# Interleaving a layer's key sums with its hot tiles, one gather step fewer written out, a table kept, and sums made in the result

## The diff under test

Keys are cut into `project` and `collect`, and TensorE does one projection, one hot tile and one sum by turns; three PSUM banks hold projections, a fourth the sums, and hot tiles use the upper half alone. Selections of the first layer have memory of their own and begin at step 4 rather than 11. `FIXED` is 56. The table of the gathers is loaded for the first layer and kept for the two behind. The rows are added in `out` itself, with a bounds check that drops those of padding, and the copy at the end is gone.

```diff
-FIXED = 57
+FIXED = 56
...
-            def tensor(self, pe):
...
+            def project(self, pe, i, k, again):
+
+                pe.wait_ge(self.in_ready, i * U + k + 1)
+                if k >= KB:
+                    pe.wait_ge(self.kv_read, i * U + k - KB + 1)
...
+                for h in range(H2):
+                    pe.matmul(ps[k % KB][:], xs[k][:, h, :], w_kv[:, h, :], start=h == 0, stop=False)
+                pe.matmul(ps[k % KB][:], ones_row[:], b_kv[:], start=False, stop=True).then_inc(self.kv_ready, 1)
+
+            def collect(self, pe, i, k, again, last):
...
+                pe.wait_ge(self.k_done, i * U + k + 1)
+                for g in range(H2):
+                    for term in (k_pos, k_exp):
...
+                        mm = pe.matmul(ps[KB][:, g * (P + 1):(g + 1) * (P + 1)],
...
-            first = 11 if l == 0 else 4
+            first = 4
...
-                            pe.wait_ge(hot_best, n if l else n - 1)
+                            pe.wait_ge(hot_best, n)
...
-                        keys.tensor(pe)
                         pe.wait_ge(low_made, 1)
-                        for i in range(6):
-                            hot_tile(i, i % 3, i > 1, i % 2)
...
+                        def group(i, again, last=False):
+                            for k in range(U):
+                                keys.project(pe, i, k, again)
+                                hot_tile(i * U + k, k % PB, again or k > 0)
+                                keys.collect(pe, i, k, again, last)
...
-                    sp.dma_start(tab[:], table_dram[0]).then_inc(tab_loaded, 16)
-                    sp.dma_start(tiles_of[:], tile_dram[0:1]).then_inc(tab_loaded, 16)
+                    if l == 0:
+                        sp.dma_start(tab[:], table_dram[0]).then_inc(tab_loaded, 16)
+                        sp.dma_start(tiles_of[:], tile_dram[0:1]).then_inc(tab_loaded, 16)
+                    else:
+                        sp.sem_inc(tab_loaded, 32)
...
-                        b = 1 if l else n % 2
+                        b = 1
...
-                                if l == 0 and n == 0:
-                                    dve.wait_ge(keys.kv_used, NT)
                                 pick_rows(n)
...
-                    sp.dma_start(out[0:HALF, :], acc[0:HALF, :]).then_inc(out_stored, 16)
-                    sp.wait_ge(out_stored, 32)
...
-                            acc, bass.IndirectOffsetOnAxis(ap=yid[k][:].bitcast(U32), axis=0), yo[k][:], None,
-                            compute_op=ALU.add).then_inc(added[k], 16)
+                            out, bass.IndirectOffsetOnAxis(ap=yid[k][:].bitcast(U32), axis=0), yo[k][:], None,
+                            bounds_check=N - 1, oob_is_err=False, compute_op=ALU.add).then_inc(added[k], 16)
...
-                    act.dma_start(out[HALF:N, :], acc[HALF:N, :]).then_inc(out_stored, 16)
```

More of the change, by code:

```diff
@@ L104, in build @@
         xb_dram = dram("xb_dram", ((EXPERTS * NT + 1) * P, XROW))
-        acc = dram("acc", (N + 2 * P, D))
         a_rows = [dram(f"a_rows{l}", (ROWS, D)) for l in range(LAYERS)]
@@ L524, in _ @@
                     step(dve.tensor_scalar(steps_f[:], wf[:], 1.0 / (WIN // K), 1.0, ALU.mult, ALU.add))
-                    step(dve.tensor_scalar(after[:], steps_f[:, 0:NW], small[:, 1:2], None, ALU.min))
+                    step(dve.scalar_tensor_tensor(after[:], steps_f[:, 0:NW], small[:, 1:2], steps_f[:, 0:NW], ALU.is_le,
+                                                  ALU.mult))
                     step(dve.tensor_scalar(gone[:], wf[:, 0:NW], float(-HS), 0.0, ALU.add, ALU.max))
@@ L647, in _ @@
                         hold(sp, table_stored, w * 48 + 48)
-                    hold(sp, pads_stored, windows * (2 * 16 * PADS) + 32)
+                    hold(sp, pads_stored, windows * (2 * 16 * PADS) + 16)
                 @block.tensor
@@ L733, in _ @@
                     act.dma_start(xb_dram[EXPERTS * NP:EXPERTS * NP + P, :], pad_row[:, 0, :]).then_inc(pads_stored, 16)
-                    act.dma_start(acc[N:N + 2 * P, :].rearrange("(b p) d -> p b d", b=2), pad_row[:, :, 0:D]
-                                  ).then_inc(pads_stored, 16)
                     windows = act.value_load(nwin[0:1, 0:1], min_val=1, max_val=NW)
@@ L955, in build @@
         hot_rows = q_room[:, 0:HU * D].rearrange("p (u d) -> p u d", u=HU)
-        den = sbr("den", [P, H2, QC])
-        quot = sbr("quot", [P, H2, QC])
+        quot_room = sbr("quot_room", [P, 2 * H2 * QC])
+        den = quot_room[:, 0:H2 * QC].rearrange("p (o q) -> p o q", o=H2)
+        quot = quot_room[:, H2 * QC:2 * H2 * QC].rearrange("p (o q) -> p o q", o=H2)
         def tile_loop(eng, body, last=None):
@@ L1062, in build @@
         vf = [shared_room[:, k * KV + 2 * D:(k + 1) * KV].rearrange("p (g e) -> p g e", g=H2) for k in range(U)]
-        assert U * KV >= 3 * HU * KH * P // 2
         loaded3, loaded_w, neg_made, neg_stored = sem("loaded3"), sem("loaded_w"), sem("neg_made"), sem("neg_stored")
@@ L1213, in build @@
         HK = K // 2
+        KB = 3
         class Keys:
@@ new lines, in project @@
+            def project(self, pe, i, k, again):
+                pe.wait_ge(self.in_ready, i * U + k + 1)
+                if k >= KB:
+                    pe.wait_ge(self.kv_read, i * U + k - KB + 1)
+                elif again:
+                    pe.wait_ge(self.kv_read, (i - 1) * U + max(j for j in range(U) if j % KB == k) + 1)
+                for h in range(H2):
+                    pe.matmul(ps[k % KB][:], xs[k][:, h, :], w_kv[:, h, :], start=h == 0, stop=False)
+                pe.matmul(ps[k % KB][:], ones_row[:], b_kv[:], start=False, stop=True).then_inc(self.kv_ready, 1)
@@ new lines, in collect @@
+            def collect(self, pe, i, k, again, last):
+                rows = LAST if last and k == U - 1 else P
+                pe.wait_ge(self.k_done, i * U + k + 1)
+                for g in range(H2):
+                    for term in (k_pos, k_exp):
+                        first = not again and k == 0 and g == 0 and term is k_pos
+                        mm = pe.matmul(ps[KB][:, g * (P + 1):(g + 1) * (P + 1)],
+                                       term[k][0:rows, g * P:(g + 1) * P], vf[k][0:rows, g, :], start=first,
+                                       stop=last and k == U - 1, skip_group_check=True)
+                mm.then_inc(self.kv_used, 1)
@@ L1261, in kv_body @@
                             act.wait_ge(self.kv_used, (i - 1) * U + k + 1)
[L1262 to L1265, removed]
+                        bank = ps[k % KB]
+                        act.copy(vf[k][:, :, 0:P], bank[:, D:2 * D].rearrange("p (g e) -> p g e", g=H2))
+                        act.activation(k_pos[k][:], bank[:, 0:D], ACT.Relu)
+                        act.activation(k_exp[k][:], bank[:, 0:D], ACT.Relu, scale=-1.0).then_inc(self.kv_read, 1)
                         act.wait_ge(self.kv_read, i * U + k + 1)
@@ L1271, in scalar @@
                 for g in range(H2):
-                    act.copy(ks_col[:, g:g + 1], ps[7][:, g * (P + 1) + P:(g + 1) * (P + 1)]).then_inc(self.ks_read, 1)
+                    act.copy(ks_col[:, g:g + 1], ps[KB][:, g * (P + 1) + P:(g + 1) * (P + 1)]).then_inc(self.ks_read, 1)
                     for q in range(P // DH):
                         head = slice(q * DH, (q + 1) * DH)
-                        act.copy(kv_bd[head, g, head], ps[7][head, g * (P + 1) + q * DH:g * (P + 1) + (q + 1) * DH])
+                        act.copy(kv_bd[head, g, head], ps[KB][head, g * (P + 1) + q * DH:g * (P + 1) + (q + 1) * DH])
                 act.wait_ge(self.ks_read, H2)
@@ L1383, in build @@
             wanted = [sbh(f"wanted{b}", [P, KP * P], F16) for b in range(PB)]
+            pick1 = [sbh(f"pick{b}", [P, HU, KH * P], BF16) for b in range(2)]
             if l == 0:
[L1385 to L1389, removed]
+                pick1.append(quot_room[:, 0:HU * KH * P // 2].bitcast(BF16).rearrange("p (u q) -> p u q", u=HU))
+            pick_of = [n % U % PB if l == 0 else n % PB for n in range(NT)]
             hot_max = sbh("hot_max", [P, D])
@@ L1417, in _ @@
                     if l == 0:
-                        keys.tensor(pe)
                         pe.wait_ge(low_made, 1)
-                        for i in range(6):
-                            hot_tile(i, i % 3, i > 1, i % 2)
[L1422 to L1425, removed]
+                        def group(i, again, last=False):
[3 more added lines that the diff above has]
+                                keys.collect(pe, i, k, again, last)
+                        group(0, False)
+                        with pe.Fori(1, NT // U - 1) as i:
+                            group(i, True)
+                        group(NT // U - 1, True, True)
+                        pe.wait_ge(keys.kv_read, NT)
+                        pe.wait_ge(keys.kv_set, 1)
                     else:
@@ L1522, in pick_rows @@
```

(20 more changed lines are left out.)

## What the kernel has to compute

```python
xn = layernorm(x)                                  # 3125 x 256; 50000 edges
for l in range(3):
    e = relu((xj - xi) @ thetas[l].T + xi @ phis[l].T)      # xi = x[src], xj = x[dst]
    agg = segment_max(e, src, num_segments=N)
    x = relu(batchnorm(agg) * gammas[l] + betas[l])
# attention on xn: q, k = elu(..) + 1;  kv = sum k v;  k_sum = sum k
mix = (q @ kv / (q @ k_sum + 1e-6)) @ wo + bo
x = x0 + gnn + mix
x = x + sum_e weight_e * (gelu(layernorm(x) @ W1[e] + b1[e]) @ W2[e] + b2[e])   # two of eight experts
```

## The kernel as it stood

| | |
|---|---|
| profiled execution, time | 2249.38 us |
| profiled execution, span | 2247.7 us |
| mean granted clock of TensorE | 0.844 |
| PE busy | 1554.8 us (69%) |
| DVE busy | 1389.2 us (62%) |
| POOL busy | 1030.7 us (46%) |
| ACT busy | 615.1 us (27%) |
| gathers into the ring, POOL | 768, 741.2 us busy, 418.5 us idle before them |

### One profiled run, no edit

One profiled execution on the slowest core, in us unless ns is written; L12 is line 12 of the kernel. 1 busy time (PEld: TensorE's weight loads), 2 busy tenths in 40 slices (PEclk: granted clock), 3 DMA queues, 4 the chain that ended last, 5 costly groups with the idle time before them and its releaser, 6 DMA issues. The chain is left out here.

```text
span 2247.7 us, 37104 instructions
## 1 busy us (share of the span) xinstructions
PE 1554.8 (69%) x9364; PEld 1130.9 (50%) x9365; DVE 1389.2 (62%) x3357; ACT 615.1 (27%) x1463; POOL 1030.7 (46%) x1062
## 2 busy tenths in 40 slices
PE   4617888756599888255775774658757755839996
PEld 3415555435246767244554663436546643726664
DVE  8875778763323788534765765536667667536664
ACT  1106777743331000154100000551100006602222
POOL 1004000006762777457565765465657672653332
PEclk9857999978799999678888897779888885569998
DMA  2009544223331444324333433143334336324444
GB/s 66 0 12 298 173 145 140 59 58 118 103 89 48 136 131 122 66 80 124 88 106 95 128 107 88 59 121 98 98 99 119 110 102 187 142 78 65 63 64 104
DMA packets 123790, 229.79 MB, mean 102 GB/s; under 512 B 25054, under 2 KB 76571, under 8 KB 123368
## 3 DMA queue, kind: packets, MB, share of 16 engines
q0 software_dynamic: 55296, 136.81, 23.4%
q1 hardware_dynamic: 67928, 89.90, 13.3%
q10 hardware_dynamic: 464, 2.00, 0.3%
HBM read 171.55 MB, written 60.27 MB: 103 GB/s over the span
## 5 line engine op out<-in xcount | busy, mean ns | idle before, releaser
L1494 POOL DMA_INDIRECT ring<-a_rows,tab x768 | 741.2, 965 | 418.5 <-DVE best L1555 217.7
L1555 DVE TENSOR_TENSOR best<-best,ring 128x256 f32 x792 | 338.3, 427 | 339.1 <-DMA ring<-a_rows,tab 130.5
L1411 PE MATMUL bank<-part,pick 128*128 128x256 bf16 x3000 | 398.1, 302 | 156.1 <-DVE hot_max L1534 156.1
L1411 PEld LDWEIGHTS bank<-part,pick 128*128 128x128 bf16 x3000 | 320.6, 108 | 239.4 <-issue 173.7
L1012 POOL DMA_INDIRECT a_rows<-a_st,rowid x75 | 72.2, 962 | 377.0 <-DVE a_st L1005 358.1
L1534 DVE TENSOR_REDUCE hot_max<-bank 128x256 f32<-128x2048 f32 x75 | 171.6, 2288 | 72.1 <-PE bank L1411 71.8
L1649 ACT ACTIVATE agg_t<-bank 128x256 f32 (+1 forms) x75 | 27.7, 383 | 684.9 <-PE bank L1638 682.7
L1411 PE MATMUL bank<-part,shared_room 128*128 128x256 bf16 x1500 | 175.7, 282 | 27.4 <-DVE shared_room L1527 25.0
L1411 PEld LDWEIGHTS bank<-part,shared_room 128*128 128x128 bf16 x1500 | 150.3, 101 | 52.8 <-DVE shared_room L1527 26.2
L2148 POOL DMA_INDIRECT acc<-yo,yid x52 | 81.1, 1560 | 137.8 <-DMA acc<-yo,yid 114.5
L875 DVE TENSOR_SCALAR ohg<-code,gq,dv_e 125x512 f16<-125x512 f16 x400 | 132.7, 413 | 3.5 <-PE bank L708 3.4
(11 more groups left out here) (410 smaller groups left out, 2496.7 us busy)
## 6 DMA issues: line engine op xcount, KB each, us to landing
xb_dram<-pad_row SPq DMA_DIRECT2D x20, 1300.0 KB, 11.7
wanted<-hot_dram SPq DMA_DIRECT2D x75, 256.0 KB, 3.5
lo_bc<-lo_dram SPq DMA_DIRECT2D x20, 625.0 KB, 4.9
ring<-a_rows,tab POOLq DMA_INDIRECT x768, 2.8
w<-in_L_ffn_W SPq DMA_DIRECT2D x16, 512.0 KB
row<-xb_dram SPq DMA_DIRECT2D x56, 130.0 KB, 2.1
xin<-x_perm POOLq DMA_DIRECT2D x1, 3212.5 KB, 16.5
xin<-in_x SPq DMA_DIRECT2D x1, 3072.0 KB
```

The lines of the kernel that those rows point to most:

```text
L1411: mm = pe.matmul(banks[:, c0:c0 + D], pick1[p][:, u, k % KH * P:(k % KH + 1) * P], parts[i][:, u, :], start=u == blocks[0] and i == 0, sto ...
L1494: pool.indirect_dma_start(ring[s % K][:], None, a_rows[l], bass.IndirectOffsetOnAxis(ap=tab[:, s:s + 1].bitcast(U32), axis=0)).then_inc(la ...
L1555: dve.tensor_tensor(m, m, ring[k][:], ALU.max).then_inc(used, 1)
```

## Timing with the edit

Change in run time: -3.4%.

The changed kernel takes 2177.16 us (median of 8 runs, 2172.93 to 2178.49) against 2253.27 us for the kernel before (8 runs), a ratio of 0.9661 (95% interval 0.9647 to 0.9674): 76 us less.

The account below looks back on a forecast made before the run. It took the gathers to set the first layer's pace while fed, TensorE coming out nearly level with them; 2253 - 45 (first layer) - 8 (table) - 12 (final copy) = 2188 us, range 2164 to 2214.

Parts of the forecast that it names:

- The gap closes: First layer: the gathers' 41 us standstill goes, and TensorE at 10.8 us a tile nearly matches ten-microsecond gather steps.
- the last hot tile near 860 and 45 us gained: First layer: the last hot tile is ready near 860 instead of 904.7, and the gathers end about 45 us earlier.
- VectorE's reduction is covered by the key sums and the next projection: First layer: 4 us of TensorE work should cover most of the 2.48 us reduction exposed by giving up half the banks.
- The gather step saves almost nothing in layers two and three: Layers two and three: hot tiles (6.71 + 2.48 us) are slower than the gathers, so one step fewer saves almost nothing.
- The table kept for the later layers, 8 us: Start of layers two and three: dropping the table load saves about 4 us a layer, 8 us in all.
- The copy at the end, 12 us: Kernel end: the copy to the output from 2235.2 to 2247.7 goes, saving 12 us.
- The way to a slower kernel: Two looped steps (11 us a layer), exposed first-layer reductions (62 us), lower clock (15 us): about 2298 us; slower 0.03.

## Looking back

### Why the prediction was right, and where its sizes were off

The main cause of the 76 us: in the first layer the gathers no longer stand still while TensorE does the keys. Before, VectorE waited 44.8 us for the last key sum with the ring of gathers full, and GpSimd idled 41 us; after, its longest idle time in that stretch is 3.0 us. It is shown from both sides. With TensorE's and ScalarE's old order put back and the rest of the change kept, the kernel took 2223.2 us, 46.0 us more; with the interleaving alone, and the step, the table's loads and the copy as before, it took 2203.6 us, 45.1 us less than the kernel before.

- **The gap closes and TensorE, with a projection, a hot tile and a key sum by turns, comes out level with the gathers: right.** After, TensorE was busy 261.8 of 262 us of keys and hot tiles, and the written gathers, those ahead of the looped step, took 322.5 us instead of 377.4 us. How little room is left is seen from putting one gather step back: 7.7 of its 10 us returned in this layer, as one stall of TensorE behind a step without a hot tile and a slow tile after it.
- **One tile's work on TensorE summed to 10.8 us, so the last hot tile near 860 and 45 us gained: the term that was mis-sized.** A turn is 10.32 us from start to start. The lengths of neighbouring matmul rows overlap (6.72 + 1.06 + 1.88 + 1.12 = 10.78 us), so they must not be added up. The Trainium skill, Perfetto Trace Analysis, section Tensor Engine Instruction (MATMUL, LD_WEIGHTS), says that a matmul's end in the profile is estimated: "the TE profile time is a model, not a measurement"; the 0.46 us of overlap here agrees. Over 25 turns that is 12 us; a slow first turn (11.62 us) and a start at 591.2 instead of 590 took part of it back, and the last hot tile ended at 852.6, 52.1 us earlier than before. The first layer's stretch of written gathers lost 54.9 us, not 45.
- **The total came nearer than its terms, in part by luck.** In the two profiled executions, 71.3 us apart, the first layer's gathers gave 54.9 us where I had 45; the stretches between the layers gave 8.1 us where I had 8, but 3.2 of that came back with the gather step and not with the table; the stretch to the end gave 10.3 us where I had 12; the rest lost 2.0 us. One term too small stood against others too large. The medians lie 76 us apart, so some 5 us of the distance between the 2188 us forecast and the 2177.2 us measured stand in no row.
- **A part that I didn't price: the exponentials.** ScalarE made those of the keys only once five tiles were read, and TensorE waited ahead of each five sums; with one made behind each tile the keys alone, all still ahead of the hot tiles, took 101 instead of 113 us, and the kernel 8.3 us less.
- **With one half of the banks given up, VectorE's reduction is covered by the key sums and the next projection: right.** TensorE has no idle row between hot tiles in the first layer.
- **The gather step saves almost nothing in layers two and three: right for the written gathers, but not for the reason given.** With it put back their stretches were 376.5 and 377.6 us against 378.0 and 377.0 us. My reason was that a hot tile (6.71 + 2.48 = 9.2 us) is slower than a step of gathers, but that step is ten microseconds, and steps with one hot tile took 10.0 to 11.2 us, as the gathers without a wait do or little more. What the rows show is that the hot tiles outnumber the steps: with one step less, one more step takes two tiles, the gathers wait another 10.4 us there, and the ten saved are spent. Some 1.5 us a layer came behind them, between the looped step and the next layer's first gather. In all the step is worth 9.3 us, most of it in the first layer.
- **The table kept for the later layers, 8 us: too much.** The 4 us a layer that I took for the load came from no row. With the table loaded again the time was 1.5 us longer (the profiled span 4.8 us) and the first gathers of the later layers came 2.8 and 2.5 us later behind the layer before, not 4 us: in the second layer the wait for the table, 11.95 us before the change, had become one of 8.57 us for small tables that VectorE makes.
- **The copy at the end, 12 us: a little too much.** With the separate buffer and its copy put back the kernel took 9.0 us more. I subtracted the whole of the copy's 12.5 us, but the end now waits for the last add itself: it comes 6.9 us behind that add's start, while the copy had begun 3.95 us behind it, so 9.5 us is what the end could give.
- **The way to a slower kernel, 2298 us by two looped steps, an exposed reduction and a lower clock, did not come about.** The looped part stayed at one step (8 looped gathers in each layer), no reduction was exposed in the first layer, and the granted clock of that stretch rose to 0.98, from 0.93 among the keys and 0.95 among the hot tiles.

### What to carry to other kernels

When two engines idle in turn, one through a stage of the other's, interleave the stages by tile, and work out the floor as the fuller engine's start-to-start time per tile times the tiles; summing the lengths of matmul rows overstates it (10.78 us against 10.32 us here). Look for memory that the two stages share and for work that a third engine does by groups of tiles: here the selections needed memory of their own, and ScalarE's exponentials by groups of five had cost 8.3 us even in the old order. What they would cost between interleaved tiles was not run. A saving counts only where its chain binds: the same gather step was worth 7.7 us in the first layer and nothing among the gathers of the other two, where the work hung on the steps was merely pushed together. Before taking a step away, count what it carries.

### What the runs showed of the hardware

- Unbroken work of TensorE kept its clock: in 262 us of keys and hot tiles with 0.2 us of idle time the granted clock was 0.98, nearly all at the upper of its two levels (2.4 GHz), and every hot tile after the first took 6.72 us; before, with waits of up to 4.1 us between hot tiles, it was 0.95 and some took 8.39 us. After a single stall of 5.73 us, with the gather step put back, the next hot tile took 9.12 us, at a granted clock of 0.73.
- An add into DRAM by indirect transfer takes GpSimd 1.56 us with a bounds check that drops rows and 1.56 us without.
- Removing a final transfer does not remove the end's wait: with the copy gone, 6.9 us passed from the start of the last add to the end of the span. The Trainium skill, DMA: Bandwidth & Descriptors, section Anatomy of one DMA — SWDGE (gpsimd) path, puts most of a transfer's fixed cost down to the receipt of its last write; the 2.4 us that GpSimd idles for the add before would fit, but no run here separates the receipt from the rest.
- The eight gathers of the looped step land faster with one step fewer ahead of them. The kernel before and the kernel after, from issue to landing:

```profile
DMA to landing us min/median/max: 3.4/4.1/5.7
```

```profile
DMA to landing us min/median/max: 2.7/3.3/3.8
```

With the step put back the median was 3.8 us. Which rows that last step fetches differs between the two; whether that is the reason wasn't tried.
